# Expert layers of a fused attention and mixture-of-experts kernel: two experts per row, shared sum bank, pair sums on VectorE

## The chip, the cores and the metric
The kernel runs on one core of a Trainium2 chip. The metric is device time in microseconds of one execution, as the median of several runs. The core has five engines with queues of their own, which run their instructions in order: TensorE (PE; its weight loads are listed as PEld), VectorE (DVE), ScalarE (ACT), GpSimd (POOL) and SyncE (SP, which here only issues DMAs). TensorE writes its results to eight PSUM banks.

## The reference, cut to what matters
For each of 16 images: a feature map (64 channels, 128 by 128) is sampled on a 32 by 32 grid; each of the 1024 points makes queries and eight sampling offsets, gathers eight interpolated points, and attends over them. The 1024 results and 128 text tokens (1152 tokens of 64 channels) go through a linear recurrence, and then through a mixture of 16 experts, which is where the change lies:

```python
h2 = h + recurrence(layernorm(h))
x2 = layernorm(h2)
weight = top2_softmax(x2 @ gate_w + gate_b)        # two of 16 experts per token
out = h2 + sum over e of weight[:, e] * ((silu(x2 @ w1[e]) * (x2 @ w2[e])) @ w3[e])
```

All 16 experts are computed for every token; weights of unchosen experts are zero.

## The kernel before, in words
Every engine's program is a string of letters (`ORDER`, line 167), one string per engine, written out by hand for all 16 images; a letter is a kind of piece (`KINDS`, line 92), and `ARGS` (line 98) lists the pieces of one image in order. An engine walks through its own string, and semaphores tie the engines together. The order on TensorE, VectorE and ScalarE is therefore fixed, and a late piece holds up everything behind it on that engine. Work of three images is interleaved: A pieces load and turn the map of a later image, D pieces weight and project the gathered points of the next, and the expert pieces belong to the current one.

The 1152 tokens of an image are three groups of 384 (`GC`). Per group the expert pieces are:

- X (letter J), one per expert on TensorE, 48 per image: two first products, each as two matmuls of 384 columns (a high and a low part of the weights, lines 665 and 666), each product into one of three `bank_h` banks in rotation. ScalarE applies silu to the first product (line 855), VectorE multiplies that by the second product into `hid` (line 1064). `hid` has `HB` = 4 buffers.
- W (letter I), one per pair of experts, 24 per image: the second products of two experts go to the two halves of the partitions of `bank_o` (line 676). VectorE multiplies `bank_o` by the token weights of the pair, `wide`, into one of `SB` = 5 buffers `scaled` (line 1071). The next W waits until that product has read the bank.
- R (letter D): a matmul that broadcasts the weights of a pair over the partitions (line 703); ScalarE copies them into `wide` (line 895).
- Z (letter K), one per half group of four pairs, 6 per image: twelve transposes (three blocks of 128 tokens, four `scaled` buffers each) accumulate in a bank of their own, `bank_z` (line 686), which sums the four pairs.
- M2 (letter q): VectorE adds the two halves of `bank_z` (two experts of each pair) to `h2` or to the running output `ob` (lines 1083 and 1084).

Other pieces that the text names: D1 (letter k, line 1172) multiplies gathered points by interpolation weights on VectorE, D2 (letter l, line 758) transposes them, D3 (letter m, line 768) makes keys and values; S1, S2 and S3 are the attention's softmax on VectorE, P7 and P8 the choice of experts. GpSimd issues the gathers (line 606).

Of the kernel before, what the change touches and what calls it, by code (L numbers as in the profile page):

```python
# [57 lines left out]
HB = 4  # L58
PAIRS = NE // 2
HALF = PAIRS // 2  # L60
SB = 5
# [19 lines left out]
def grid():  # L81
# [80 lines left out]
    ("X", "pe"): [(i, j) for i in range(3) for j in range(16)],  # L162
# [16 lines left out]
        "aJaJaIBJDJDIlDJKDJIDlDJmDJIDmtJluJIvJlJImJKmxJIlJzaJlIJmaJmBIaDJlDJIDalDJaDmJDKDIDmtJauJlIaJlvIJamJb",
        "mbJIbbJbbxbJKIblJzIlJcmJdJmBIJDlJDIDeDlDJmDJKDIDmtJluJIJlvhJiImJamJaIJxaJKIJzaIJaaJJaaIBJDJDIlDJKDJI",  # L180
        "DlDJmDJIDmtJluJIvJlJImJKmxJIlJzaJlIJmaJBmIDaJDlDJIDalDJaDmJDKDItmJuaJlIaJlvIJamJbmbJIbbbJbxbJKIblJzI",
        "lJcmJdJmBIJDlJDIDeDlDJmDJKDIDmtJluJIJlvhJiImJamJaIJxaJKIJzaIJaaJJaaIBJDJDIlDJKDJIDlDJmDJIDmtJluJvIJl",
        "JImJKmxJIlJzaJlIJmaJBmIDaJDlDJIDalDJaDmJDKDItmJuaJlIaJlvIJamJbmbJIbbbJbxbJKIblJzIlJcmJdJmBIJDlJDIDeD",
# [1139 lines left out]
```

## Time and profile before
| | |
|---|---|
| median of 3 runs | 2185.52 us (2184.48 to 2186.85) |
| profiled execution, its own time | 2186.57 us |
| its span, first to last instruction | 2184.7 us |
| busy: TensorE, VectorE, ScalarE, GpSimd | 2018.6, 1778.5, 1182.2, 1507.9 us |
| mean granted TensorE clock | 0.972 of full speed |

The page of the profile lists busy time by engine, a strip of tenths over 40 equal slices, the chain of work that ended last, and the costliest groups of instructions. Matmuls are pipelined: their recorded durations overlap, so the sum of a group's durations is more than its busy time, and the distance between two starts is what a matmul costs in a run of them. fp32 matmuls of a W are recorded as two each.

### The profile page before, as it was taken

How to read it: one execution, taken by the hardware profiler on the slowest of the kernel's cores; microseconds unless marked ns; L12 is line 12 of the kernel's file. 1: busy time of each engine (PE TensorE's matmuls, PEld its weight loads, DVE VectorE, ACT ScalarE, POOL GpSimd, SP SyncE). 2: the span in 40 equal slices, each digit the busy share in tenths (PEclk: the TensorE clock that was granted, in tenths of full speed). 3: DMA queues.
4: the chain of work that ended last, by engine and by line, in shares of the span. 5: the costliest groups of instructions: out<-in, count | busy, mean ns of one | idle time of the engine just before them, and what ended most of it. 6: DMA issues, size and time to landing. Idle time of an engine off the chain costs nothing.

```text
span 2184.7 us, 42403 instructions
## 1 busy us (share of the span) xinstructions
PE 2018.6 (92%) x13713; PEld 1526.5 (70%) x13713; DVE 1778.5 (81%) x4342; ACT 1182.2 (54%) x3048; POOL 1507.9 (69%) x1753
## 2 busy tenths in 40 slices
PE   3468999999999999999999999999999999999988
PEld 1356767777677777777777676767777677777755
DVE  0357888988889898888989888898988888898885
ACT  1135556556555655555565555556555565654543
POOL 0587877687786867768686877867687786868600
PEclk9679999999999999999999999999999999999999
DMA  7978556476675646666564666756466665522200
GB/s 209 273 202 225 157 142 186 118 195 175 178 194 138 183 122 181 179 178 195 135 180 119 189 180 180 195 141 183 118 190 168 185 195 155 164 86 75 67 3 7
DMA packets 363306, 346.60 MB, mean 159 GB/s; under 512 B 49488, under 2 KB 313808, under 8 KB 362960
## 3 DMA queue, kind: packets, MB, share of 16 engines
q1 hardware_dynamic: 313936, 209.60, 35.8%
q0 software_dynamic: 49152, 134.28, 21.1%
q8 instruction: 113, 1.85, 0.4%
q14 instruction: 105, 0.86, 0.1%
HBM read 205.90 MB, written 137.89 MB: 157 GB/s over the span
## 4 chain that ended last, share of the span: by engine, by line
PE 68%; DVE 12%; POOL 10%; issue 7%; ACT 2%; DMA 0%; DVEq 0%; ACTq 0%; POOLq 0%
PE bank_h L665 11%; PE bank_o L676 11%; PE bank_h L666 9%; PE bank_d L758 9%; PE bank_d L768 9%; POOL gath L606 8%; PE bank_z L686 4%; PE bank_p L703 4%; PE bank_a L780 2%; DVE hid L1064 2%; DVE v_sb L1200 2%; PE bank_p L722 2%; DVE v_sb L1207 1%; POOL rest L613 1%; PE bank_p L721 1%
## 5 line engine op out<-in xcount | busy, mean ns | idle before, releaser
L606 POOL DMA_INDIRECT gath<-table,idx x1024 | 1129.4, 1103 | 257.1 <-issue 239.4
L665 PE MATMUL bank_h<-xsplit,w 128*128 128x384 f32 x1536 | 587.6, 383 | 26.3 <-DVE hid L1064 24.4
L666 PE MATMUL bank_h<-xsplit,w 128*128 128x384 f32 x1536 | 521.9, 340 | 0.0
L855 ACT ACTIVATE silu<-bank_h 128x384 f32<-128x384 f32 x768 | 382.1, 498 | 234.6 <-PE bank_h L666 232.8
L1064 DVE TENSOR_TENSOR hid<-silu,bank_h 128x384 f32<-128x384 f32 x768 | 419.5, 550 | 78.9 <-ACT silu L855 71.4
L665 PEld LDWEIGHTS bank_h<-xsplit,w 128*128 128x128 f32 x1536 | 293.7, 191 | 138.2 <-issue 81.3
L1172 DVE TENSOR_TENSOR wsam<-gath,cw 128x1024 f32<-128x1024 f32 x256 | 312.6, 1221 | 45.7 <-PE bank_d L758 27.8
L676 PE MATMUL bank_o<-hid,w_sb 128*64 128x384 f32 x1536 | 336.6, 517 | 11.0 <-DVE scaled L1071 10.0
L758 PE MATMUL bank_d<-eye,wsam 128*128 128x128 f32 x2048 | 276.9, 279 | 30.7 <-DVE wsam L1172 28.6
L666 PEld LDWEIGHTS bank_h<-xsplit,w 128*128 128x128 f32 x1536 | 294.3, 192 | 2.4
L758 PEld LDWEIGHTS bank_d<-eye,wsam 128*128 128x128 f32 x2048 | 237.5, 144 | 68.4 <-DVE wsam L1172 44.1
L768 PE MATMUL bank_d<-w_kv,samT 128*128 128x256 f32 x1024 | 276.8, 393 | 6.1 <-ACT v_sb L915 3.8
L895 ACT COPY wide<-bank_p 128x384 f32<-128x384 f32 x384 | 185.0, 482 | 154.4 <-PE bank_p L703 153.5
L626 POOL TENSOR_SCALAR lns<-lns 128x3 f32<-128x3 f32 x96 | 45.7, 476 | 303.9 <-ACT lnsq L861 300.3
L780 PE MATMUL bank_a<-eye,xin 128*128 128x128 f32 x1024 | 172.5, 295 | 60.7 <-ACT pixmaj L930 28.5
L1071 DVE TENSOR_TENSOR scaled<-bank_o,wide 128x384 f32<-128x384 f32 x384 | 212.1, 552 | 12.5 <-PE bank_o L676 8.6
L768 PEld LDWEIGHTS bank_d<-w_kv,samT 128*128 128x128 f32 x1024 | 181.8, 192 | 52.4 <-issue 24.8
L613 POOL MEMSET rest<- 1x400 f32 x512 | 215.9, 422 | 0.2
L930 ACT COPY pixmaj<-bank_a 128x512 f32<-128x512 f32 x256 | 150.5, 588 | 119.8 <-PE bank_a L780 117.2
L780 PEld LDWEIGHTS bank_a<-eye,xin 128*128 128x128 f32 x1024 | 129.1, 150 | 96.2 <-issue 57.8
L1178 DVE TENSOR_TENSOR k_sb<-k_sb,q_sb 128x256 f32<-128x256 f32 x256 | 107.8, 421 | 102.4 <-ACT v_sb L915 102.0
L911 ACT COPY k_sb<-bank_d 128x256 f32<-128x256 f32 x256 | 95.3, 372 | 155.6 <-PE bank_d L768 155.0
(159 smaller groups left out, 2675.0 us busy)
## 6 DMA issues: line engine op xcount, KB each, us to landing
table<-pixmaj SPq DMA_DIRECT2D x80, 1024.0 KB, 12.3
xin<-x_dram SPq DMA_DIRECT2D x256, 256.0 KB
table<-pixmaj SPq DMA_DIRECT2D x32, 960.0 KB
table<-pixmaj SPq DMA_DIRECT2D x16, 1088.0 KB
gath<-table,idx POOLq DMA_INDIRECT x1024
out_dram<-ob SPq DMA_DIRECT2D x48, 96.0 KB, 7.0
interp_sb<-interp_dram SPq DMA_DIRECT2D x1, 1024.0 KB, 5.3
wide<-w_dram SPq DMA_DIRECT2D x2, 512.0 KB, 8.5
```

The lines of the kernel that those rows point to most:

```text
L606: pool.indirect_dma_start(out=gath[buf][:, p, :, :].rearrange("p a c -> p (a c)"), out_offset=None, in_=table[par], in_offset=bass.Indirec ...
L613: nc.gpsimd.memset(rest[:], 0.0).then_inc(rested, 1)
L665: mm(bank[:, 0:GC], w12[:, e, which, 0, :], xsplit[gp][:], start=True, stop=False)
L666: mm(bank[:, 0:GC], w12[:, e, which, 1, :], xsplit[gp][:], start=False, stop=True).then_inc(ready, 1)
L676: last = mm(bank_o[C * h:C * (h + 1), 0:GC], w3_sb[:, 2 * q + h, :], hid[:, (2 * n + h) % HB, :], start=True, stop=True)
L758: last = mm(bank_d[:, 128 * (2 * f + pair):128 * (2 * f + pair + 1)], wsam[:, corner, 2 * pair:2 * pair + 2, :].rearrange("p n c -> p (n c)"),
L768: last = mm(bank_d[:, 256 * i:256 * (i + 1)], samT[:, 2 * f + i, :], w_kv[:], start=True, stop=True)
L780: last = mm(bank_a[:, 128 * r:128 * (r + 1)], xin[u % 2][:, HW * (4 * (c % 2) + r):HW * (4 * (c % 2) + r + 1)], eye[:], start=True, stop=T ...
L855: nc.scalar.activation(silu[e % 2][:], bank_h[r][:, 0:GC], ACT.Silu).then_inc(silu_done, 1)
L1064: tt(hid[:, n % HB, :], silu[e % 2][:], bank_h[r][:, 0:GC], ALU.mult).then_inc(hid_done, 1)
L1071: tt(scaled[n % SB][:], bank_o[:, 0:GC], wide[:, q, :], ALU.mult).then_inc(eo_scaled, 1)
L1172: tt(wsam[:].rearrange("p a n c -> p n a c"), gath[j % GB][:, 4 * f:4 * f + 4, :, :], spread(w, 3, C), ALU.mult).then_inc(weighted, 1)
```

## The change
Five edits go together.

1. `bank_h` has four banks instead of three; an expert of even number uses banks 0 and 1, one of odd number 2 and 3. The first product waits for the silu of the expert two before it, the second for that expert's `hid`.
2. A piece X on TensorE is now two experts in a row, eight matmuls; ScalarE and VectorE keep one piece per expert.
3. `bank_z` is gone: the sums Z are written to `bank_o`, between the second products of one half group and those of the next. The first W of a half therefore waits for M2 of the half before (`mix_v`).
4. VectorE adds the scaled outputs in pairs: an even pair goes into one of two buffers `paired`, an odd one into `odd`, and an add puts both into `paired`. Z has six transposes instead of twelve.
5. `HB` is 6 instead of 4 (`hid`); `SB` is 2 instead of 5 (`paired`).

The order strings are written anew (one line of TensorE and of VectorE, from the middle, is shown for each; letters are given above). Besides TensorE, where X has half as many letters, the engines keep the number of letters of each kind.

```diff
-HB = 4
+HB = 6
-SB = 5
+SB = 2
...
     "pe": (
-        "mxJIlJzaJlIJmaJBmIDaJDlDJIDalDJaDmJDKDItmJuaJlIaJlvIJamJbmbJIbbbJbxbJKIblJzIlJcmJdJmBIJDlJDIDeDlDJmD",
+        "JaBmIDaJDlIDaJDlDaKDmDImDJtaluIaJlvIamJbmbIbbbbJxbKblJIzlIcJmIBmDdJDlIDeDlDJDmDKmDJItluIlJvhIimJmIaa",
...
     "dve": (
-        "JjImJymJnIEJxJqIFJzJGIAJJsIkJJIktJuqJIkJmJImnJkJvwIJkJIymJqmxnJIkJzJIAJmkJsImnkJJItkuJmJqImnJEJkIFJv",
+        "EJxJqFIJzJGIAJJsIkJJIktJuJqkJJImImnJJkIvwJJkyImJJmqnxkJIzJIAJkmJsImnJkItJuJkqmImnJEJkFIJvwJIGmJmynJI",
...
-        scaled = [sb(f"scaled{i}", [128, GC]) for i in range(SB)]
+        paired = [sb(f"paired{i}", [128, GC]) for i in range(SB)]
+        odd = sb("odd", [128, GC])
...
-        bank_h = [ps(f"bank_h{i}") for i in range(3)]
+        bank_h = [ps(f"bank_h{i}") for i in range(4)]
-        bank_o, bank_z = ps("bank_o"), ps("bank_z")
+        bank_o = ps("bank_o")
...
                     if kind == "X":
-                        g, e = args
+                        g, first = args
...
-                        if e == 0:
+                        if first == 0:
                             pe.wait_ge(x2_split, NGRP * b + g + 1)
-                        for which, ready in ((0, h1_ready), (1, h2x_ready)):
-                            r = (2 * (NE * g + e) + which) % 3
-                            bank = bank_h[r]
-                            if which == 0:
-                                wait(pe, hid_done, n - 1)
-                            else:
-                                wait(pe, silu_done, n)
-                            mm(bank[:, 0:GC], w12[:, e, which, 0, :], xsplit[gp][:], start=True, stop=False)
-                            mm(bank[:, 0:GC], w12[:, e, which, 1, :], xsplit[gp][:], start=False,
-                               stop=True).then_inc(ready, 1)
+                        for e in (first, first + 1):
+                            n = SLOTS * b + NE * g + e
+                            for which, ready, free in ((0, h1_ready, silu_done), (1, h2x_ready, hid_done)):
+                                bank = bank_h[2 * (e % 2) + which]
+                                wait(pe, free, n - 1)
+                                mm(bank[:, 0:GC], w12[:, e, which, 0, :], xsplit[gp][:], start=True, stop=False)
+                                mm(bank[:, 0:GC], w12[:, e, which, 1, :], xsplit[gp][:], start=False,
+                                   stop=True).then_inc(ready, 1)
...
                         pe.wait_ge(hid_done, 2 * n + 2)
                         wait(pe, eo_scaled, n)
+                        if q % HALF == 0:
+                            wait(pe, mix_v, 2 * (n // HALF))
...
                         pe.wait_ge(eo_scaled, n + HALF)
-                        wait(pe, mix_v, 4 * (NGRP * b + g) + 2 * half)
+                        pe.wait_ge(eo_paired, (n + HALF) // 2)
                         for k in range(GT):
-                            for q in range(HALF):
-                                last = mm(bank_z[:, 128 * k:128 * (k + 1)], scaled[(n + q) % SB][:, 128 * k:128 * (k + 1)],
-                                          eye[:], start=q == 0, stop=q == HALF - 1, is_transpose=True)
+                            for q in range(0, HALF, 2):
+                                last = mm(bank_o[:, 128 * k:128 * (k + 1)], paired[(n + q) // 2 % SB][:, 128 * k:128 * (k + 1)],
+                                          eye[:], start=q == 0, stop=q == HALF - 2, is_transpose=True)
...
-                        wait(dve, mix_ready, (n - SB) // HALF + 1)
-                        tt(scaled[n % SB][:], bank_o[:, 0:GC], wide[:, q, :], ALU.mult).then_inc(eo_scaled, 1)
+                        if q % 2:
+                            dve.wait_ge(eo_paired, n // 2)
+                        else:
+                            wait(dve, mix_ready, (n // 2 - SB) // 2 + 1)
+                        mine = odd if q % 2 else paired[n // 2 % SB]
+                        tt(mine[:], bank_o[:, 0:GC], wide[:, q, :], ALU.mult).then_inc(eo_scaled, 1)
+                        if q % 2:
+                            dve.wait_ge(eo_scaled, n + 1)
+                            even = paired[n // 2 % SB]
+                            tt(even[:], even[:], odd[:], ALU.add).then_inc(eo_paired, 1)
...
-                        both = bank_z[:, 0:GC].rearrange("p (k h c) -> p k h c", k=GT, h=2)
+                        both = bank_o[:, 0:GC].rearrange("p (k h c) -> p k h c", k=GT, h=2)
```

## Rows read from the trace of the kernel before
**Rows 1.** The page: busy time by engine, and TensorE's tenths over 40 slices.
```profile
PE 2018.6 (92%) x13713; PEld 1526.5 (70%) x13713; DVE 1778.5 (81%) x4342; ACT 1182.2 (54%) x3048; POOL 1507.9 (69%) x1753
...
PE   3468999999999999999999999999999999999988
```

**Rows 2.** The page: the chain that ended last, shares by engine.
```profile
PE 68%; DVE 12%; POOL 10%; issue 7%; ACT 2%; DMA 0%; DVEq 0%; ACTq 0%; POOLq 0%
```

**Rows 3.** The timeline, VectorE: one instruction in two following images (start us, us).
```profile
1016.15 2.23 DVE L1200 TENSOR_TENSOR v_sb<-v_sb,score 128x2048 f32<-128x2048 f32 x1
...
1143.87 2.23 DVE L1200 TENSOR_TENSOR v_sb<-v_sb,score 128x2048 f32<-128x2048 f32 x1
```

**Rows 4.** Windows over one image: length; PE, PEld, DVE, ACT, POOL busy (instructions); clock; DMA.
```profile
961.00:982.20 21.20, 21.20 (x126) 16.02 (x127) 16.09 (x30) 10.47 (x30) 17.16 (x22) 1.00 0.70 208
982.20:1003.40 21.20, 21.20 (x141) 17.12 (x140) 19.30 (x54) 12.84 (x37) 15.35 (x19) 1.00 0.38 94
1003.40:1024.60 21.20, 21.20 (x182) 15.79 (x184) 16.90 (x31) 14.64 (x35) 18.34 (x20) 1.00 0.95 257
1024.60:1045.80 21.20, 21.00 (x205) 16.44 (x194) 19.32 (x53) 10.24 (x28) 17.95 (x22) 1.00 0.59 182
1045.80:1067.00 21.20, 21.20 (x130) 16.45 (x129) 18.29 (x51) 12.54 (x35) 7.24 (x8) 1.00 0.09 24
1067.00:1088.20 21.20, 17.19 (x97) 12.69 (x95) 20.32 (x54) 12.89 (x29) 17.65 (x22) 0.92 0.91 240
sum 127.20, PE 122.99 PEld 94.52 DVE 110.22 ACT 73.61 POOL 93.68; mean PE 20.50 PEld 15.75 DVE 18.37 ACT 12.27 POOL 15.61
```

**Rows 5.** The chain in order of time (start us, us, what), around one sum.
```profile
1090.41 0.17 PE bank_h L666
1090.59 1.31 PE bank_z L686 x12
```

**Rows 6.** Groups by form: TensorE and its weight loads (busy, mean ns | idle before).
```profile
L665 PE MATMUL bank_h<-xsplit,w 128*128 128x384 f32 x1536 | 587.6, 383 | 26.3 <-DVE hid L1064 24.4 <-ACT silu L855 1.6
L666 PE MATMUL bank_h<-xsplit,w 128*128 128x384 f32 x1536 | 521.9, 340 | 0.0
...
L686 PE MATMUL bank_z<-eye,scaled 128*128 128x128 f32 x1152 | 143.2, 274 | 1.2 <-DVE scaled L1071 0.7
...
L665 PEld LDWEIGHTS bank_h<-xsplit,w 128*128 128x128 f32 x1536 | 293.7, 191 | 138.2 <-issue 81.3 <-DVE hid L1064 45.7 <-ACT silu L855 3.7
```

**Rows 7.** Groups by form: VectorE.
```profile
L1064 DVE TENSOR_TENSOR hid<-silu,bank_h 128x384 f32<-128x384 f32 x768 | 419.5, 550 | 78.9 <-ACT silu L855 71.4 <-DVE dispr L1154 0.3 <-issue 0.2
L1172 DVE TENSOR_TENSOR wsam<-gath,cw 128x1024 f32<-128x1024 f32 x256 | 312.6, 1221 | 45.7 <-PE bank_d L758 27.8 <-DMA gath<-table,idx 16.9
...
L1084 DVE TENSOR_TENSOR ob<-bank_z,ob 128x192 f32<-128x192 f32 x96 | 34.3, 358 | 3.3
...
L1052 DVE TENSOR_TENSOR x2n<-lnx,lns 128x384 f32<-128x384 f32 x48 | 26.7, 556 | 13.8 <-POOL lns L629 13.3
...
L1083 DVE TENSOR_TENSOR ob<-bank_z,h 128x192 f32<-128x192 f32 x48 | 16.9, 353 | 3.5 <-PE bank_z L686 3.4
...
L1146 DVE TENSOR_TENSOR disp<-iota_e,top_f 128x48 f32<-128x48 f32 x48 | 10.0, 208 | 1.7
```

**Rows 8.** Windows: the halves of the sixth window, and the last 85 us.
```profile
1067.00:1077.60 10.60, 9.83 (x66) 7.48 (x62) 10.33 (x27) 7.74 (x14) 9.04 (x12) 1.00 0.73 172
1077.60:1088.20 10.60, 7.36 (x32) 5.21 (x33) 9.99 (x28) 5.15 (x17) 8.61 (x11) 0.84 1.09 308
...
2100.00:2185.00 85.00, 77.86 (x413) 50.23 (x412) 54.17 (x145) 36.79 (x94) 3.14 (x6) 0.99 0.03 6
```

**Rows 9.** The timeline in the sixth window, TensorE (idle before, releaser in brackets).
```profile
1078.68 0.45 PE L665 MATMUL bank_h<-xsplit,w 128*128 128x384 f32 x1 [0.95 <-DVE hid L1064]
...
1084.68 0.52 PE L666 MATMUL bank_h<-xsplit,w 128*128 128x384 f32 x1
...
1085.00 0.52 PE L665 MATMUL bank_h<-xsplit,w 128*128 128x384 f32 x1
```

More of the change, by code:

```diff
@@ L161 @@
     ("W", "dve"): [(i, j) for i in range(3) for j in range(8)],
-    ("X", "pe"): [(i, j) for i in range(3) for j in range(16)],
+    ("X", "pe"): [(0, 0), (0, 2), (0, 4), (0, 6), (0, 8), (0, 10), (0, 12), (0, 14), (1, 0), (1, 2), (1, 4), (1, 6), (1, 8), (1, 10), (1, 12), (1, 14), (2, 0), (2, 2), (2, 4), (2, 6), (2, 8), (2, 10), (2, 12), (2, 14)],
     ("X", "act"): [(i, j) for i in range(3) for j in range(16)],
@@ L179 @@
[L179 to L183, printed above, removed]
@@ new lines @@
+        "ImJmxKlJIzalImJaBmIDaJDlIDaJDlDaKDmDImDJtaluIaJlvIamJbmbIbbbJbxbKblzJIlcmIJBmIDdDJlDIDeDlDJDmDKmtJIu",
+        "lIJlvhIimJmIaaxJaKazJIaaIaJaIBJDIlDJDKlDJDIDmDImDJtluIvJlImJmxKlJIzalImJamBIDaJDlIDaJDlDaKDmDImDJtal",
+        "uIaJlvIamJbmbIbbbbxbJKblzJIlcIJmBImDdJDlDIDeDlDJDmDKmtJIulIJlvhIimJmIaaxJaKazJIaaIaJaIBJDIDlDJDKlDJD",
+        "IDmDImtJulvIJlImJmxKlJIzalImJamBIaDJDlDIDalDJDamDKmDJItaluIaJlvIambbbmJIbbbxbJbKlJIzlIcJmIdBmJDlIDeD",
+        "lDJDmDKmDJDItluIJlvhIimJmIaaxJaKazJIaaIaJaIBJDIlDJDKlDJDIDmDImDJtluIvJlImJmxKlJzalImIJaBmIDaJDlIDaJD",
@@ new lines @@
+        "lDaKDmDImDJtaluIaJlvIamJbmbIbbbbxbJKblzJIlcIJmBImDdJDlDIDeDlDJDmDKmtJIulIJlvhIimJmIaaxJaKazJIaaIaJaI",
+        "BJDIDlDJDKlDJDIDmDImtJulvIJlIJmxKmJIlzaIlJmaIBmDaJDlDIDalDJDamDKmDJItaluIaJlvIamJbmbIbbJbbxbKblJIzlI",
+        "cJmImBdJDlIDeDlDJDmDKmDJDItluIJlvhIimJmIaaxJaKazJIaaIJaaIBJDIlDJDKlDJDIDmDImDJtluIvJlImJmxKlJIzalIaJ",
+        "mIBmDaJDlDIDalDJDamDKmDJItaluIaJlvIambbbmJIbbbxbJbKlJIzlIcJmIdBmJDlDIDeDlDJDmDKJDmItluIlJvhIimJmIaax",
+        "JaKazJIaaIaJaIBJDIDlDJDKlDJDIDmDImtJulvIJlImJmxKlJIzalImJamBIaDJDlDIDalDJDamDKmDIJtaluIaJlvIamJbmbIb",
@@ new lines @@
+        "bbbxJbKblJIzlIcJmIdBmDJDlDIDeDlDJDmDKmtJIulIJlvhIimJmIaaxJaKazJIaaIJaaIBJDIDlDJDKlDJDIDmDImtJulvIJlI",
+        "mJmxKlJIzalImJamBIaDJDlDIDalDJDamDKmDJItaluIaJlvIambbbmJIbbbbxblJKzlJIcJImBdmIDJDlDIDeDlDJDmDKmtJuIl",
+        "IJlvhIimJmIaaxJaKazJIaaIaJaIBJDIDlDJDKlDJDIDmDImtJulvIJlImJmxKlJIzalImJaBmIDaJDlIDaJDlDaKDmDImDJtalu",
+        "IaJlvIamJbmbIbbbbxJbKblzcJIldIJmBImDJDlDIDeDlDJDmDKJtmIulIJlvhIimJmIaaxJaKazJIaaIaJaIBJDIlDJDKlDJDID",
+        "mDImDJtluIvJlImJmxKlJzalImJIaBmIDaJDlIDaJDlDaKDmDImDJtaluIaJlvIamJbmbIbbbbJxbKblJIzlIcJmImBdJDlIDeDl",
@@ new lines @@
+        "JJaBmDaJsJDDaJJDlDaDmDmDJJtaEuaJJlawmJJmJJxbJJlzcJJmmBdJsJDDDlDJJDmDmDJJDgtuJJlhwmJJmaaxJJaEaJJzaaaJ",
+        "JaBJsJDDJJDlDJJDDmDmDJJtuJJwlJJmxmJJazlJJmaBmDaJsDJDDalDJJDamDmDJJtaEuaJJlamJJwmJJxbJJlzcJJmdBmDJsDJ",
+        "DDDlDJJDmDJJtmguJJlhwmJJmxJJEJJzJJBJsJDDDJJDlDJJDDmDmtJJuJwJlmJJmxJJlzmJJmBDDJsJDlDJJDmDmDJJDtEuJJlm",
+        "wJJmxJJJJlzmJJBmDsDJJDlDJJDmDmDJJDtuJJlwmJJmJJxEJJzJJBJsJDDJJDDJJDDJJDDJJtuJJwJJxJJzBJsJDDJJDDJJDDJJ",
+        "DDJJtuJJwJJxJJzBJJDDJJDDJJDDJJDDJJJJJJJJ",
@@ L264 @@
+        "CrpHpCrppCppCrppCrppCHrppCppCrppCrpHpCrppCppCrppCrpHpCrppCppCrppCrppCHrppCppCrppCrpHpCrppCppCrppCrpp",
+        "CHrppCppCrppCrpHpCrppCppCrppCrpHpCrppCppCrppCrHCrrrrrrrr",
     ),
@@ L997, in setup_phases @@
                 step(ts(c_st[:], c_st[:], col[:, 13:14], None, ALU.mult))
-                nc.vector.memset(scaled[0][:, 0:8], 0.0).then_inc(setup_done, 1)
+                nc.vector.memset(odd[:, 0:8], 0.0).then_inc(setup_done, 1)
             def setup_rot():
```

149 lines of the change are left out of this document (65 added, 84 removed).

## The prediction
> **What bounds the kernel now.** I read the page's head first. TensorE is busy 92% of the span, VectorE 81%, and the tenths show TensorE at nine from the fifth slice of 54.6 us to the last but two [rows 1]. The chain of waits says the same: 68% of it is TensorE, 12% VectorE [rows 2]. A share of the whole span hides stretches with other limits, so next come windows over one image. The same VectorE instruction starts at 1016.15 and 1143.87 us, so an image takes 127.7 us [rows 3]; six windows of 21.2 us cover one [rows 4]. Five of them have TensorE full (21.0 to 21.2 of 21.2). The sixth is different: TensorE 17.19, VectorE 20.32. In all six TensorE has 122.99 us and VectorE 110.22. How full can VectorE get? In the half window from 1067.0 it is busy 10.33 of 10.60, or 97% [rows 8]; I take that as full. So TensorE sets the pace in most of the image, VectorE in a last part, and VectorE's spare time is about 13 us per image.
>
> **The change part by part.** Durations come from the profiled execution: span 2184.7, its own time 2186.57, about 1.1 us above the median of 2185.52.
>
> *Sums (Z).* Twelve transposes per half group become six. The chain shows one such run of 12 taking 1.31 us [rows 5], so six save 0.655; 96 halves: 63 us of TensorE. (Half of that group's busy time would be 72 [rows 6]; the chain's figure leaves out the drain that overlaps the next work, so I take it.)
>
> *Two experts per row (X).* A row of matmuls that follows other work starts with a weight load that nothing hides. The first line of an expert costs 587.6 us of busy time, the second, whose load is always hidden, 521.9 [rows 6]; the 65.7 us between them are 768 starts. Half of the starts go: 33 us. From the loads' side the bound is higher: the load stood idle 138.2 us ahead of L665 [rows 6], and half is 69. Some of what is freed returns where two other pieces now meet, so I take 45, nearer the lower end.
>
> *Four banks.* They replace a rotation of three. Waits of L665 on earlier products are 26.3 us in all [rows 6], and most of these are VectorE being late with hid, which still has to finish before the bank is used again. I take 0; bounds 26 less to 26 more.
>
> *Pair adds.* They are new on VectorE: 192 of 128x384, both inputs in SBUF. The nearest rows are L1052, of that very size, at 556 ns, and L1084 at 358 ns for half the size [rows 7]: I take 0.556. Each waits for the product ahead of it on its own engine; the linked small operations show 1.7 us of idle for 48, or 35 ns [rows 7]. Together 192 x 0.591 = 113 us. Nothing leaves VectorE: products, hid and the two output adds keep their number.
>
> *Sharing bank_o.* The sums now land in the second products' bank. Within TensorE's order this adds a wait: the first W of each half waits for M2, two adds of 0.355 [rows 7], and everything behind it on TensorE queues too; Z waits for the last pair add. bank_z let W run ahead. I cost it at nothing where the written order puts work in between (for example K l D J D I: a transpose group, two broadcasts and a whole two-expert row between sum and next W). Without that cover it costs M2 and what stands ahead of it in VectorE's queue: 0.71 to 1.9 us a half, 68 to 180 us. I take 0 on the path, and the upper part becomes a rival.
>
> *Six hid buffers* let experts run two further ahead of W; no wait on them shows now, so 0. The paired buffers are reused behind a sum that W has waited for already: 0. ScalarE, GpSimd and SP keep their instructions and DMAs; a few letters move. Their bound is the wait on gathered rows, 16.9 us [rows 7], either way; I take 0.
>
> **The sum.** TensorE loses 108 us, 6.7 per image; VectorE gains 113, 7.1 per image. Taken as TensorE's alone that would be -5%. It isn't: at 110.2 + 7.1 = 117.3 us VectorE passes TensorE's 116.3. I go through the six windows [rows 4] with 1.18 us more VectorE and 1.12 less TensorE in each; a window cannot become shorter than its VectorE time over 0.97. First, third and fifth: 20.08 each (the fifth is just at VectorE's limit, 20.07). Second: (19.30 + 1.18) / 0.97 = 21.1. Fourth: the same, 21.1. Sixth, paced by VectorE already: 21.2 + 1.18 = 22.4. Sum 124.9 for 127.2: 2.3 us less per image. From 218 to 2100 us there are 14.7 images: 35 us. The last 85 us have TensorE 77.86 and VectorE 54.17 [rows 8]; there the whole saving of one image counts, some 6 us. The start is limited by loads and the first gathers: 0. Total 41 us: 2186.6 - 41 = 2146 for the profiled execution, 2145 against the median.
>
> The width of a window is a choice: it says how far a late stretch can be made up. If nothing is smoothed and both terms count in full, an image is 7.1 - 6.7 = 0.4 longer, 6 us in all. If all is smoothed, an image takes 117.3 / 0.97 = 120.9, 6.3 less: 93 + 6 = 99 us, 2087. The order on VectorE keeps its interleaving, so I stay between, with 21 us.
>
> **The rivals.**
> *Full smoothing.* The longer reach of six buffers and four banks lets TensorE run through VectorE's long operations. For it: 13 us of spare time per image. Against: the order of queues is fixed, and the sixth window shows the engines failing to overlap. 2090 us.
>
> *An exchange without gain.* Every stretch with VectorE over 90% gives back what TensorE saved; the change does not do what its smaller sums promise. For it: windows two, four and six. 2186 us.
>
> *Slower: the shared bank.* The place is the first W after each sum. In the sixth window TensorE stands 0.95 us for a hid product queued on VectorE [rows 9]; M2 would stand in that same queue. If an M2 has one gather product (1221 ns) and one hid (550 ns) [rows 7] ahead of it without cover, a half loses 1.77 us against 1.12 saved: 96 x 0.65 = 62 more, 2247 us. It decides from 1.12 us of bare wait per half. Against it is the written distance.
>
> *Slower: the clock.* After TensorE's idle time in the sixth window the granted clock of its second half is 0.84 [rows 8], which is 3.4 us at 1.2 instead of 2.4 GHz, and first matmuls there follow each other by 0.32 us instead of 0.17 [rows 9, 5]: 1.7 us of TensorE work lost. If windows two and four now idle as the sixth does, two more such falls per image cost 3.4 x 14.7 = 50 us over my forecast: 2195. The Trainium skill, "TensorE: Matmul & The Clock Gate", section "Why this matters for your kernels", warns of this: TensorE should have no long idle gaps between bursts of matmuls, or its clock drops back. By that rule this change, which takes work from TensorE and gives it to the engine it waits for, is the wrong way round. The sixth window agrees; the fourth, with TensorE at 21.00, kept 1.00.
>
> **How the numbers follow.** Forecast 0.48 (its own range 2115 to 2172), full smoothing 0.12, exchange 0.12, shared bank 0.17, clock 0.11. Faster 0.60, same 0.12, slower 0.28, where same is within 0.2% (4.4 us), about what runs of this kernel can tell. The range 2098 to 2205 takes in forecast, exchange and clock, and leaves out about half of full smoothing and most of the shared bank, a bit under 0.2.
>
> **What would show it.** Sums of 576 transposes and some 72 us busy; the first-line and second-line times of X some 33 us apart instead of 66; a new group of 192 adds at 0.55 to 0.56 us; VectorE near 1892 us, 88% of the span; TensorE near 1910, 89%. Waits of TensorE on hid, on scaled products and on M2 would grow. Wrong if W's wait after a sum appears with over 1 us a half, if the adds are much dearer than 0.556, if the clock's mean falls well under 0.97 in the middle, or if TensorE is still full everywhere.

## The result and the profile after

The changed kernel is slower: 2212.94 us (median of 6 runs) against 2185.36 us for the kernel before on the same chip, a ratio of 1.0124 [1.0111, 1.0137]. The forecast was 2145, range 2098 to 2205. The profiled execution has a span of 2209.4 us and a mean granted clock of 0.960 (0.972 before).

The page after: busy time by engine, TensorE's tenths, the chain of waits [rows 1, 2].

```profile
PE 1970.8 (89%) x13137; PEld 1487.0 (67%) x13137; DVE 1862.0 (84%) x4534; ACT 1191.1 (54%) x3048; POOL 1515.3 (69%) x1753
...
PE   2468889999998999999999998999999999989988
...
POOL 32%; PE 29%; DVE 23%; issue 13%; ACT 1%; DMA 1%; DVEq 0%; POOLq 0%; ACTq 0%
```

TensorE is busy for 48 us less, VectorE for 84 more. TensorE's share of the chain has fallen from 68% to 29%, VectorE's has risen from 12% to 23%, and GpSimd, whose work is the same, has gone from 10% to 32%.

Groups by form after, TensorE [rows 6] (L661 and L662 are the two lines of X, L674 is W, L684 Z, L734 the transposes of the normalised tokens, P6):

```profile
L661 PE MATMUL bank_h<-xsplit,w 128*128 128x384 f32 x1536 | 561.5, 366 | 1.7 <-DVE hid L1062 1.5
L662 PE MATMUL bank_h<-xsplit,w 128*128 128x384 f32 x1536 | 528.3, 344 | 0.0
L674 PE MATMUL bank_o<-hid,w_sb 128*64 128x384 f32 x1536 | 342.3, 524 | 54.1 <-DVE paired L1073 25.3 <-DVE odd L1073 23.6 <-DVE ob L1090 4.1
...
L684 PE MATMUL bank_o<-eye,paired 128*128 128x128 f32 x576 | 80.3, 276 | 7.7 <-DVE paired L1077 7.1
...
L734 PE MATMUL bank_p<-eye,x2n 128*128 128x128 f32 x144 | 27.2, 302 | 26.4 <-DVE x2n L1050 26.3
```

The same view, VectorE [rows 7]:

```profile
L1077 DVE TENSOR_TENSOR paired<-paired,odd 128x384 f32<-128x384 f32 x192 | 107.3, 559 | 6.6
...
L1050 DVE TENSOR_TENSOR x2n<-lnx,lns 128x384 f32<-128x384 f32 x48 | 26.7, 556 | 37.5 <-POOL lns L628 37.5
```

Z and the adds have the sizes forecast: 63 us less, and 559 ns each. X's two lines are 33 us apart instead of 66, as forecast, but together they have only 19.7 us less, not 45: the first lost 26.1, and the second gained 6.4. New are three waits: W for the product of the W before it (48.9 of its 54.1 us, 11.0 in all before), P6 for `x2n` (26.3, before 2.8), and `x2n` for the norm that GpSimd makes (37.5, before 13.3 [rows 7]).

Six windows over one image after, beginning where those of [rows 4] begin in theirs (length; PE, PEld, DVE, ACT, POOL busy with instructions; clock, DMA share, GB/s):

```profile
970.70:992.20 21.50, 21.50 (x122) 15.33 (x121) 17.08 (x33) 11.54 (x31) 17.19 (x21) 0.94 0.67 204
992.20:1013.70 21.50, 20.96 (x129) 16.82 (x130) 19.75 (x55) 12.56 (x34) 18.40 (x22) 1.00 0.36 98
1013.70:1035.20 21.50, 21.13 (x159) 15.88 (x161) 19.28 (x36) 15.63 (x37) 18.50 (x20) 1.00 0.90 252
1035.20:1056.70 21.50, 18.00 (x199) 14.51 (x198) 18.15 (x52) 9.03 (x26) 18.18 (x22) 1.00 0.59 179
1056.70:1078.20 21.50, 21.46 (x128) 16.27 (x127) 19.06 (x49) 12.04 (x34) 5.26 (x7) 1.00 0.05 14
1078.20:1099.70 21.50, 17.35 (x98) 12.87 (x97) 20.64 (x58) 12.28 (x24) 17.97 (x21) 0.92 0.86 232
```

By the forecast's rule a stretch is as long as the fuller of TensorE and VectorE. The fourth window breaks it: 18.00 and 18.15 of 21.5, both idle. GpSimd's 18.18 there are not a free 15% either, since 3.3 us more go by between its gathers, as issue time that isn't counted as busy: together 21.5, the whole window.

The timeline after, first inside that window (VectorE, GpSimd, TensorE in order of time), then GpSimd from the last gather of an image to the first of the next:

```profile
1035.23 0.42 DVE L1184 TENSOR_TENSOR k_sb<-k_sb,q_sb 128x256 f32<-128x256 f32 x1
...
1035.65 0.96 POOL L605 DMA_INDIRECT gath<-table,idx  x1 [0.30 <-issue]
...
1037.40 0.88 POOL L628 TENSOR_TENSOR lns<-lns,neghalf 128x3 f32<-128x3 f32 x1
...
1038.31 0.56 DVE L1050 TENSOR_TENSOR x2n<-lnx,lns 128x384 f32<-128x384 f32 x1 [2.66 <-POOL lns L628]
...
1038.92 0.55 PE L734 MATMUL bank_p<-eye,x2n 128*128 128x128 f32 x3 [2.66 <-DVE x2n L1050]
...
1055.81 0.94 POOL L605 DMA_INDIRECT gath<-table,idx  x1 [0.30 <-issue]
...
1057.54 1.88 POOL L628 TENSOR_TENSOR lns<-lns,neghalf 128x3 f32<-128x3 f32 x1
1062.04 1.67 POOL L620 TENSOR_TENSOR off_s<-off_s,neghalf 128x8 f32<-128x8 f32 x1 [2.62 <-DVE off_s L1229]
1076.88 0.20 POOL L625 TENSOR_SCALAR lns<-lns 128x3 f32<-128x3 f32 x1 [13.17 <-ACT lnsq L859]
...
1078.63 1.12 POOL L605 DMA_INDIRECT gath<-table,idx  x1 [0.62 <-DVE idx L1258]
```

The norm stands behind a gather in GpSimd's queue; VectorE waits 2.66 us for the norm, and TensorE as long for VectorE. Below, an image's GpSimd time is split into a gather phase (start of the first of its 64 gathers to the end of the last) and a pause (from there to the next image's first gather; 21.9 us here). Both are means over nine images, the fifth to the thirteenth: before 110.4 + 16.5 = 126.9 us, after 107.2 + 21.7 = 128.9. The sum is the time of an image whoever sets the pace; it says where GpSimd's part of an image goes, and no more.

That loop could be read before. GpSimd's groups in the kernel before (busy, mean ns | idle before):

```profile
L606 POOL DMA_INDIRECT gath<-table,idx x1024 | 1129.4, 1103 | 257.1 <-issue 239.4 <-DVE idx L1252 16.7 <-DVE wsam L1172 1.0
L613 POOL MEMSET rest<- 1x400 f32 x512 | 215.9, 422 | 0.2
L629 POOL TENSOR_TENSOR lns<-lns,neghalf 128x3 f32<-128x3 f32 x96 | 90.0, 938 | 8.0
L626 POOL TENSOR_SCALAR lns<-lns 128x3 f32<-128x3 f32 x96 | 45.7, 476 | 303.9 <-ACT lnsq L861 300.3
L621 POOL TENSOR_TENSOR off_s<-off_s,neghalf 128x8 f32<-128x8 f32 x16 | 27.8, 1736 | 67.3 <-DVE off_s L1223 66.9
```

Busy time and issue time are 1129.4 + 239.4 + 215.9 + 90.0 + 45.7 + 27.8 = 1748 us, 109.3 per image. And its timeline at the end of an image:

```profile
1047.31 0.95 POOL L606 DMA_INDIRECT gath<-table,idx  x1 [0.30 <-issue]
...
1048.65 1.69 POOL L621 TENSOR_TENSOR off_s<-off_s,neghalf 128x8 f32<-128x8 f32 x1
1062.92 0.19 POOL L626 TENSOR_SCALAR lns<-lns 128x3 f32<-128x3 f32 x1 [12.58 <-ACT lnsq L861]
...
1064.66 1.12 POOL L606 DMA_INDIRECT gath<-table,idx  x1 [0.62 <-DVE idx L1252]
```

From the end of the offsets' power (L621, piece B1) to the next first gather 14.3 us pass, a way through other engines; after it is 14.9. One norm of GpSimd's own runs in that time, 0.19 + 0.85 = 1.0 us, and is in the 109.3 already. So by estimate an image was hardly to be had under 109.3 + 14.3 - 1.0 = 122.6 us with this queue. It took 127, a slack of 4.4, and the forecast's windows asked for 2.3 of them, with every piece arriving in time.

GpSimd's string is rewritten like the others. At the end of an image the last gather stood between a norm and the offsets' power (letters `soe`); now it comes ahead of both (`ose`). L620 now stands right behind a norm, and it has to wait for VectorE as well, 2.62 us here. Busy and issue time are 109.6 us per image after; on the same reckoning that order needs 109.6 + 2.6 + 14.9 - 1.0 = 126.1 us, more than the 124.9 of the forecast.

### The profile page after: what moved, and what is told of

It reads as the page before. It is cut to its first block, busy times and chain, and to the rows that moved or that the text cites. A ratio compares the mean times of both kernels' runs of the same rounds, so it can differ in the third digit from the quotient of the medians.

```text
span 2209.4 us, 41440 instructions
## 1 busy us (share of the span) xinstructions
PE 1970.8 (89%) x13137; PEld 1487.0 (67%) x13137; DVE 1862.0 (84%) x4534; ACT 1191.1 (54%) x3048; POOL 1515.3 (69%) x1753
## 4 chain that ended last, share of the span: by engine, by line
POOL 32%; PE 29%; DVE 23%; issue 13%; ACT 1%; DMA 1%; DVEq 0%; POOLq 0%; ACTq 0%
POOL gath L605 25%; PE bank_h L661 5%; POOL rest L612 4%; PE bank_h L662 4%; PE bank_o L674 4%; PE bank_d L756 4%; DVE hid L1062 4%; PE bank_d L766 3%; POOL lns L628 2%; DVE wsam L1178 2%; PE bank_p L701 2%; DVE v_sb L1213 2%; DVE odd L1073 1%; PE bank_o L684 1%; DVE paired L1073 1%
## 5 line engine op out<-in xcount | busy, mean ns | idle before, releaser
L605 POOL DMA_INDIRECT gath<-table,idx x1024 | 1146.7, 1120 | 255.3 <-issue 237.9
L661 PE MATMUL bank_h<-xsplit,w 128*128 128x384 f32 x1536 | 561.5, 366 | 1.7 <-DVE hid L1062 1.5
L662 PE MATMUL bank_h<-xsplit,w 128*128 128x384 f32 x1536 | 528.3, 344 | 0.0
L853 ACT ACTIVATE silu<-bank_h 128x384 f32<-128x384 f32 x768 | 368.6, 497 | 170.8 <-PE bank_h L662 163.8
L1062 DVE TENSOR_TENSOR hid<-silu,bank_h 128x384 f32<-128x384 f32 x768 | 409.2, 549 | 21.3 <-ACT silu L853 13.0
L674 PE MATMUL bank_o<-hid,w_sb 128*64 128x384 f32 x1536 | 342.3, 524 | 54.1 <-DVE paired L1073 25.3
L1178 DVE TENSOR_TENSOR wsam<-gath,cw 128x1024 f32<-128x1024 f32 x256 | 312.5, 1221 | 44.3 <-DMA gath<-table,idx 21.4
L661 PEld LDWEIGHTS bank_h<-xsplit,w 128*128 128x128 f32 x1536 | 299.6, 195 | 35.6 <-issue 26.2
L662 PEld LDWEIGHTS bank_h<-xsplit,w 128*128 128x128 f32 x1536 | 299.5, 195 | 1.4
L625 POOL TENSOR_SCALAR lns<-lns 128x3 f32<-128x3 f32 x96 | 37.4, 390 | 283.0 <-ACT lnsq L859 278.5
L674 PEld LDWEIGHTS bank_o<-hid,w_sb 128*64 128x64 f32 x1536 | 79.2, 137 | 150.3 <-issue 138.2
L701 PE MATMUL bank_p<-dispT,sel 128*128 128x384 f32 x384 | 158.3, 412 | 6.8 <-ACT wide L893 5.6
```

The costliest lines, as they stand in the source:

```text
L605: pool.indirect_dma_start(out=gath[buf][:, p, :, :].rearrange("p a c -> p (a c)"), out_offset=None, in_=table[par], in_offset=bass.Indirec ...
L661: mm(bank[:, 0:GC], w12[:, e, which, 0, :], xsplit[gp][:], start=True, stop=False)
L662: mm(bank[:, 0:GC], w12[:, e, which, 1, :], xsplit[gp][:], start=False, stop=True).then_inc(ready, 1)
L674: last = mm(bank_o[C * h:C * (h + 1), 0:GC], w3_sb[:, 2 * q + h, :], hid[:, (2 * n + h) % HB, :], start=True, stop=True)
L701: mm(bank_p[:, 0:GC], sel[:, 128 * q:128 * (q + 1)], dispT[:], start=True, stop=True).then_inc(wide_ready, 1)
L853: nc.scalar.activation(silu[e % 2][:], bank_h[r][:, 0:GC], ACT.Silu).then_inc(silu_done, 1)
```

## The experiments

Each ratio is against the kernel before on the same chip (2187.0 to 2187.4 us). "Half-rate" is the time at a granted clock of 0.5 in the profiled run, which is 2 x (1 - mean clock) x span but for rounding: before 126 us, after 177.

**The parts, first in the old order.** Pair sums alone: edit 4 of the change on the kernel before, `bank_z` kept.

```diff
-                            for q in range(HALF):
+                            for q in range(0, HALF, 2):
...
+                            tt(even[:], even[:], odd[:], ALU.add).then_inc(eo_paired, 1)
```

> The kernel before with the pair adds alone: own bank for sums, three banks, one expert per row, four hid buffers, old order; six transposes per sum, 192 adds on VectorE. Load theory: VectorE paces the last part of each image and gets 113 us, TensorE is let off 63: 2200 to 2235 us. Order theory: the adds are harmless in the old order, and TensorE, which is full, gains part of 63: 2150 to 2186 us. Shared-bank theory: as the order theory, 2150 to 2186 us.

2190.83 us, 1.0019 [1.0007, 1.0032]: no gain. The same adds, but twelve transposes as before, each `paired` buffer read twice:

```diff
+                            for q in range(HALF):
+                                last = mm(bank_z[:, 128 * k:128 * (k + 1)], paired[(n + q) // 2 % SB][:, 128 * k:128 * (k + 1)],
```

> The kernel before with the 192 adds on VectorE and no saving on TensorE: own bank for sums, twelve transposes (each paired buffer taken twice, so the output counts pairs double), three banks, old order. Load theory with a large share on the path, as the run with small adds suggests (33 of 75 us): 2225 to 2245 us, that is, the six transposes less were worth some 40 us to the run with pair sums alone. If added VectorE work is mostly hidden in the old order: 2190 to 2205 us, and the six transposes less were worth little.

2230.64 us, 1.0201 [1.0183, 1.0219]. So 113 us more on VectorE cost 43 us (38%), and six transposes less, 63 us on TensorE, bring back 40. The exchange is even. Part of both is the clock's: half-rate is 165 us here, 104 with pair sums alone and 126 before, so up to 19 of the 43 and 30 of the 40. With one add per half, and nine transposes:

```diff
+                            for q in range(3):
+                                last = mm(bank_z[:, 128 * k:128 * (k + 1)], ring[(3 * n // HALF + q) % SB][:, 128 * k:128 * (k + 1)],
```

> The kernel before with pair sums for the first two pairs of each half alone: 96 adds on VectorE instead of 192, nine transposes a sum instead of twelve; own bank for sums, three banks, one expert per row, old order; four ring buffers and one odd one. The runs so far price 192 adds in the old order at 43 us and six transposes less at 40. Even prices give half of each, -20 + 22: 2185 to 2192 us. If VectorE's price rises with its load, as the run with half-width adds hints (11 us for the first half, 23 for the second), the first 96 adds cost some 15 us and the last pair's scaled product needs no add ahead of the sum: 2172 to 2183 us, under the kernel before.

2190.72 us, 1.0017 [1.0008, 1.0026]: even again. The shared bank alone, in the old order (four M2s of VectorE moved so that it can run):

```diff
+                        if q % HALF == 0:
+                            wait(pe, mix_v, 2 * (n // HALF))
...
+                                last = mm(bank_o[:, 128 * k:128 * (k + 1)], scaled[(n + q) % SB][:, 128 * k:128 * (k + 1)],
```

> The kernel before with sums and second products in one bank, and with the wait of the first W of each half for M2; three banks for first products, one expert per row, twelve transposes, five scaled buffers, the old order but for four output adds that are moved ahead of a product on VectorE. In the old order a W stands directly behind each sum. Shared-bank theory, as my prediction priced it bare: 0.7 to 1.9 us a half, 2250 to 2360 us. If TensorE finds cover or VectorE has the M2 done at once: 2187 to 2210 us.

2270.96 us, 1.0392 [1.0374, 1.0411]. W in the groups by form:

```profile
L678 PE MATMUL bank_o<-hid,w_sb 128*64 128x384 f32 x1536 | 335.5, 514 | 91.7 <-DVE ob L1085 79.2 <-DVE scaled L1072 11.3 <-DVE hid L1065 0.8
```

Without the new order each half loses 84 / 96 = 0.87 us, inside the bounds of 0.71 to 1.9 that the prediction gave. Four banks added to this, one expert per row as before:

```diff
+                            bank = bank_h[2 * (e % 2) + which]
+                            wait(pe, free, n - 1)
```

> The run with the shared bank alone, with four banks for first products (banks by the expert's parity) and nothing else: old order, one expert per row, twelve transposes. TensorE's waits for hid ahead of first products were 19 us there. If the four banks are worth their own waits: 2250 to 2268 us. If they do nothing without two experts in a row: 2268 to 2275 us. If they, and not the new order, make up for the shared bank (the run without adds is at 2195): under 2220 us.

2270.05 us, 1.0380 [1.0364, 1.0396]: without the rows they are worth nothing. And the new order without them (one expert per piece, `bank_z` kept, no adds):

```diff
-HB = 4
+HB = 6
...
+        "aDJJDIDJJlDImDJJmDIlDJJDIaKaalammalJJIaltJJumvImJJlIxaIalzJJmKamBalDbbJJDIDJJDIDlDJJDmDImtJJulvIbbJJ",
```

> The kernel before in the new written order: own bank for sums, three banks in rotation, no pair adds, twelve transposes per sum (even pairs counted double, odd ones left out), the two experts of a row as two pieces side by side, six hid buffers, which that order needs. Engine work is that of before. Order theory: 2200 to 2225 us. Load and shared-bank theories: 2165 to 2192 us, as before or better, since experts side by side save some weight loads.

2305.63 us, 1.0535 [1.0518, 1.0553]. TensorE, groups by form:

```profile
L667 PE MATMUL bank_h<-xsplit,w 128*128 128x384 f32 x1536 | 592.2, 386 | 77.0 <-ACT silu L857 66.4 <-DVE hid L1066 2.4
```

Two experts next to each other wait for a bank's silu when three banks rotate; the fourth bank is what the row needs, and with it such waits are 1.7 us in all.

**How much the adds cost in the changed kernel.** The add cut to 8 columns, then to 192, then left out (twelve transposes again):

```diff
+                            tt(even[:, 0:8], even[:, 0:8], odd[:, 0:8], ALU.add).then_inc(eo_paired, 1)
```

> The changed kernel with its pair add cut from 384 to 8 columns; every wait, sum and piece of the order stays. The rest of the odd pairs' outputs is left out of the sums. VectorE loses about 192 x 0.39 = 75 us. If VectorE's added work is the cause (load theory), the time falls by some 40 to 75 us, to 2140 to 2175 us, under the kernel before. If the new written order or the shared bank makes the waits, the adds are mostly hidden beside them: 2195 to 2213 us.

```diff
+                            tt(even[:, 0:192], even[:, 0:192], odd[:, 0:192], ALU.add).then_inc(eo_paired, 1)
```

> The changed kernel with pair adds of 192 columns instead of 384 (the other half of the odd pairs' outputs is left out). VectorE loses 192 x 0.2 = 38 us. If the price of VectorE's work is even: halfway between the run with 8 columns and the changed kernel, 2194 to 2200 us. If it sets in at a point where VectorE is full: nearer one of the ends, under 2188 or over 2206 us.

```diff
+                            for q in range(HALF):
+                                last = mm(bank_o[:, 128 * k:128 * (k + 1)], paired[(n + q) // 2 % SB][:, 128 * k:128 * (k + 1)],
```

> The changed kernel with no pair add, and with twelve transposes per sum again, each paired buffer taken twice (odd pairs are left out of the output, even ones count double). Two experts per row, four banks, the shared bank, six hid buffers and the new order stay. TensorE gets 63 us back, VectorE loses 113. Load theory: 2150 to 2180 us, no slower than before, since only the 45 us of TensorE saved by rows are left beside an unburdened VectorE. Order theory: 2195 to 2215 us. Shared-bank theory: 2200 us or more, since the wait for M2 stands behind a longer sum.

2179.40, 2190.01 and 2195.50 us: 0.9963 [0.9949, 0.9977], 1.0014 [1.0002, 1.0025], 1.0036 [1.0023, 1.0049]. Without the adds the new order is still 8 us slower than the kernel before, where the prediction had 45 less for its rows. GpSimd has 20% of its chain, and its gather phase and pause are 105.9 + 22.0 us: the longer pause comes with the new order, not with the adds. The first half of the add costs 11 us, the second 23; half-rate time goes 126, 148, 177. GpSimd's busy time goes the same way, 1490.6, 1501.3 and 1515.3 us, with gathers of 1101, 1105 and 1120 ns; that the adds cost time by way of GpSimd is not shown by this, as each figure is from one profiled execution. The adds on GpSimd, in the kernel before with pair sums:

```diff
+                    elif kind == "Y":
...
+                        nc.gpsimd.tensor_tensor(even[:], even[:], odd[n % 2][:], ALU.add).then_inc(eo_paired, 1)
```

> The kernel before with pair sums whose adds GpSimd makes: own bank for sums, six transposes, three banks, one expert per row, old order; each sum stands about 1.8 us of TensorE work later, and the output adds 1.8 us of VectorE work later, since GpSimd answers late; three paired and two odd buffers. If VectorE's load was what cancelled the 63 us of TensorE: 2140 to 2170 us. If GpSimd's adds are slow beside its gathers, or the sums wait for them: 2190 us or more.

2311.25 us, 1.0581 [1.0552, 1.0611], the worst of all, with 12 x 1.03 us more per image in GpSimd's queue: its gather phase is 118.2 us (110.4 before), the image 134.7. The kernel loses 124 us. That does not single out GpSimd's queue: GpSimd stood 182 us waiting for odd products, the sums stand later on TensorE, and VectorE, without the adds, was busy for 1932.6 us (1778.5 before), since, among others, its instructions with two SBUF inputs took longer (last section). It shows that the adds are dearer on GpSimd, and not by which engine.

**Is it the letter of the norm?** The norm's piece on GpSimd one gather piece earlier for two of three groups:

```diff
-        "ooowooooooosewooooooosoooooowoooooosooooooowoooooosewooooooosoooooowoooooosooooooowoooooosewooooooos",
+        "oowoooooooosewooooooosooooowooooooosoooooowooooooosewooooooosooooowooooooosoooooowooooooosewooooooos",
```

> The changed kernel with one thing moved in GpSimd's order: the second layer norm's two small operations stand one gather piece (two gathers and a pause, some 2.8 us) earlier for the second and third group of tokens. In the changed kernel TensorE stood 26 us for the normalised tokens that wait for them, before 3.5. If the written order is a main cause of the loss, most of these 23 us come back: 2188 to 2202 us. If VectorE's load is the cause and that wait only stands where another would: 2206 to 2216 us. A gather that comes later instead could make it slower.

2231.65 us, 1.0207 [1.0187, 1.0227]: slower still, so this theory fell. P6's wait did fall, from 26.4 to 12.5 us, but W's rose from 54.1 to 76.6, and most of the increase is for M2 (4.1 to 24.9):

```profile
L674 PE MATMUL bank_o<-hid,w_sb 128*64 128x384 f32 x1536 | 341.3, 522 | 76.6 <-DVE paired L1073 26.0 <-DVE ob L1090 24.9 <-DVE odd L1073 24.5
...
L734 PE MATMUL bank_p<-eye,x2n 128*128 128x128 f32 x144 | 24.9, 283 | 12.5 <-DVE x2n L1050 12.5
```

The fifth to the thirteenth image take 128.7 us each, as in the changed kernel; the loss lies in images before and behind them. With half the adds on top:

```diff
+                            for q in range(3):
+                                last = mm(bank_o[:, 128 * k:128 * (k + 1)], (*paired, odd)[q][:, 128 * k:128 * (k + 1)],
```

> The changed kernel with one add per half (first two pairs; the second pair's two products go to the sum unpaired), nine transposes, and the small operations of the norm one gather piece earlier as in the run beside it. VectorE loses 56 us, TensorE gets 31 back. By the slopes so far (23 us for the last 39 of VectorE, 40 us for 63 of TensorE): 2213 - 32 + 20 = 2201 us, less what the moved norm gives; 2180 to 2202. Under 2183 it would beat both kernels.

2220.64 us, 1.0165 [1.0150, 1.0179]: 11 us under the run before it, and still slower than the changed kernel.

**Are W's new waits the loss?** The changed kernel with `bank_o` made free:

```diff
-                        wait(pe, eo_scaled, n)
-                        if q % HALF == 0:
-                            wait(pe, mix_v, 2 * (n // HALF))
...
+                        tt(mine[:], wide[:, q, :], wide[:, q, :], ALU.mult).then_inc(eo_scaled, 1)
...
+                        link(mix, tt(ob[gp][:], base, base, ALU.add))
```

> The changed kernel with the second products' bank made free for all: VectorE's products by wide, and its two output adds, take their inputs from SBUF instead of the bank (same sizes and numbers, other values, so the output is not the reference's), and W waits neither for the product before it nor for M2. 'The bank is what the change loses': in the changed kernel W stands idle for 54 us, so about 2160 us, ratio 0.987 to before. 'VectorE's order paces TensorE': W's idle time goes, the wait comes back at X, P6 or the next hid, and the time stays within 12 us of the changed kernel, 2200 to 2213. In both the half-rate clock time is to be read: if it falls with the waits, from 61 us in the 1250 of the middle towards 20, part of the gain is the clock's.

2225.48 us, 1.0169 [1.0156, 1.0182]. TensorE, groups by form (L671 is W, L688 the transposes of the chosen experts' weights, L731 P6):

```profile
L671 PE MATMUL bank_o<-hid,w_sb 128*64 128x384 f32 x1536 | 339.5, 523 | 0.3 <-DVE hid L1059 0.3
...
L688 PE MATMUL bank_p<-eye,dispr 128*64 128x128 f32 x144 | 28.1, 310 | 58.1 <-DVE dispr L1157 57.5
...
L731 PE MATMUL bank_p<-eye,x2n 128*128 128x128 f32 x144 | 26.3, 294 | 38.3 <-DVE x2n L1047 38.3
```

W's 54 us are gone, and 56 have come up where TensorE waits for the norm and the choice of experts (26.4 and 13.8 us after). The gathers are longer here, 1145 ns against 1120, some 26 us more in GpSimd's queue, so this run alone does not clear the bank. Only M2's wait taken away (its adds read SBUF), then both without the adds, then both in the kernel before:

```diff
-                        if q % HALF == 0:
-                            wait(pe, mix_v, 2 * (n // HALF))
```

> The changed kernel with only the output adds M2 taking their inputs from SBUF (the output is not the reference's), so that the first W of a half waits for its predecessor's product and no longer for M2. 'The shared bank costs on the path', as in the old order (+84 us): 30 us or more less than the changed kernel, 2180. 'The written order covers it', as predicted: nothing to 8 us less (the wait shows as 4.1 us), 2205 to 2213.

> The changed kernel without pair adds (twelve transposes again, each paired buffer read twice) and with the bank made free as in the first of these runs; the output is not the reference's. If W's waits are what the new order loses without the adds, 42 us less than the run without adds (2195.5): some 2153. If the waits only move, 2185 to 2196. The difference to the first of these runs is what the adds cost where W waits for nothing: 17 us if the bank has no part in their price, under 5 if it has.

> The control: the kernel before with the same two inputs taken from SBUF and W's wait for the product before it left out; the output is not the reference's. W stood idle there for 11 us: 2174 to 2187, ratio 0.995 to 1.000 in both theories. If it is well under 2174, taking inputs from SBUF has a gain of its own, which has to come off the other three.

2217.41, 2205.10 and 2191.35 us: 1.0127 [1.0111, 1.0143], 1.0090 [1.0072, 1.0107], 1.0020 [1.0011, 1.0029]. None is faster for the wait that it has lost. The last is the control: taking inputs from SBUF costs 4 us there, though its gathers grew as much (1136 ns, 1103 before); in the changed kernel, where GpSimd has 41% of the chain, it is 10 by the ratios. The cleaner pair is the third against the run without adds: W's 43.7 us of waits are gone, the gathers are 1101 ns against 1094, and the time is 10 us longer. So in the new order W's waits are not what the time hangs on. Between the first and the third lie 20 us, the price of the adds where W waits for nothing; with W's waits it was 17, so the runs give the bank no part in it.

**Is it GpSimd's queue?** In the nine runs of the new order with four banks and memsets, the changed kernel's among them, GpSimd has 20 to 41% of the chain; in those of the old order, its own adds apart, 4 to 14%. No memsets between its gathers, in the changed kernel and in the one before:

```diff
-RESTS = 1
+RESTS = 0
```

> The changed kernel without GpSimd's 512 small memsets between gathers (422 ns each, 10% of GpSimd's time). 'GpSimd's order has become one of the things that pace the kernel': its gathers are 25% of the chain of waits now, and the chain goes through them into the norm that TensorE's P6 waits for, so shorter gaps between gathers bring 10 to 30 us of the 27 back, 2183 to 2203. 'VectorE and the clock alone': within 5 us of the changed kernel, 2208 to 2218. If the memsets keep gathers from colliding with each other or with VectorE, gathers lengthen (mean 1120 ns now) and it is no faster, or slower.

> The control: the kernel before without the same memsets. GpSimd is 10% of its chain: 2180 to 2190, ratio 0.997 to 1.002, in both theories; a gain as large as in the run with the changed kernel would mean that the memsets simply cost time everywhere.

| | us | ratio to before | gather phase + pause | TensorE busy | half-rate |
|---|---|---|---|---|---|
| before | 2187.00 | 1 | 110.4 + 16.5 | 2018.6 | 126 |
| before, no memsets | 2175.70 | 0.9947 [0.9933, 0.9961] | 108.7 + 17.7 | 2016.1 | 117 |
| after | 2212.94 | 1.0124 [1.0111, 1.0137] | 107.2 + 21.7 | 1970.8 | 177 |
| after, no memsets | 2162.81 | 0.9886 [0.9871, 0.9902] | 102.6 + 22.8 | 1948.0 | 129 |

The changed kernel gains 50 us, the kernel before 11. In the changed kernel the gathers' mean is as it was (1123 ns, before this edit 1120), and so is VectorE's `hid` (548 and 549), so the gain is room in GpSimd's queue. In the kernel before, the gathers went from 1103 to 1073 ns, and it gained only 11. (The changed kernel's time stands beside 2185.36 us for the kernel before; by the ratios its gain is 52.) The page's chain and two groups of the changed kernel without memsets:

```profile
PE 61%; DVE 26%; issue 9%; POOL 2%; ACT 2%; DMA 1%; DVEq 0%; POOLq 0%; ACTq 0%
```

```profile
L674 PE MATMUL bank_o<-hid,w_sb 128*64 128x384 f32 x1536 | 337.8, 518 | 50.5 <-DVE odd L1073 24.1 <-DVE paired L1073 23.8 <-DVE ob L1090 1.5
...
L734 PE MATMUL bank_p<-eye,x2n 128*128 128x128 f32 x144 | 24.9, 282 | 9.5 <-DVE x2n L1050 9.5
```

GpSimd falls from 32% to 2% of the chain and P6's wait from 26.4 to 9.5 us, while W still waits 50.5 (9.4 in the kernel before without memsets): W's wait was not what made the change a loss. This version computes the whole reference and is the fastest of all that ran. It beats the kernel before by 24 us, and the kernel before without memsets by 12.9, which is what the change is worth once GpSimd has room.

**Expectations that missed.** The small add (2179.40), the half add (2190.01) and pair sums alone (2190.83) fell between their ranges. Dearer than every range were the new order with three banks (2305.63), half the adds (2220.64), the free bank (2225.48), M2's wait taken away (2217.41), the free bank without adds (2205.10) and the control of these (2191.35). Both runs without memsets gained more than expected, the changed kernel 20 us more than its best range.

## Why the prediction was wrong

- **Z and the adds:** right in size (63 us, and 192 x 0.593 us with the idle time ahead of them).
- **X at 45 us, the loads' side included:** too large, and taken as path. The two lines have 19.7 us less, 26.0 with the memsets left out of both kernels; 49 of the 138.2 us on the loads' side were waits for hid and silu [rows 6]. Without the adds the new order is 8 us slower than before, not 45 faster. TensorE's busy time fell by 48 us (68 without memsets in both kernels), not 108.
- **Four banks at 0, hid at 0:** The first products' waits fell from 26.3 to 1.7, which the 0 did not foresee, and the whole kernel was no faster for it. The banks are worth nothing alone, but the rows need them.
- **The shared bank at 0 on the path:** held in the new order. M2's wait shows as 4.1 us, and taking it away gains nothing; in the old order it would have cost 84. The rival built on it did not come to pass.
- **The sum by windows** is the step that failed: it made each stretch as long as the fuller of TensorE and VectorE ("a window cannot become shorter than its VectorE time over 0.97") and left out a third in-order queue. GpSimd stood at nothing, with the wait on gathered rows as its bound; that wait rose only from 16.9 to 21.4 us, while the wait for GpSimd's norm went from 13.3 to 37.5. GpSimd's 69% busy hid 239 us of issue time and a loop of at least some 122.6 us per image, against the 124.9 asked for. In the new order that loop needs some 126 and takes 128.9, because the pause grew by more than the gather phase shrank: +2.0 us an image where the forecast had -2.3. With room in GpSimd's queue the same kernel is 50 us faster.
- **VectorE's spare 13 us per image** would not take the adds for nothing: 38% of them was path even in the old order, with up to 19 of those 43 us the clock's.
- **The clock rival** has its mechanism in the trace (half-rate 126 to 177 us) but not where it was named: the windows two and four kept 1.00, and new is the 0.94 of the first. Nor is it the first cause: with the same adds and without memsets it is 129. TensorE's busy time for the same instructions then falls from 1970.8 to 1948.0, so some 23 of those 50 us at most are the clock's, and they went with the stalls. The Trainium skill, "TensorE: Matmul & The Clock Gate", section "Why this matters for your kernels", warns of idle gaps between bursts; the trace agrees: between 500 and 1750 us TensorE idled for 81.0 us in the changed kernel and for 64.8 without memsets.

Open: with GpSimd relieved the change brings 12.9 us, not 41. Against its control it has more idle time on TensorE (64.8 against 33.8 us between 500 and 1750), its W waits 50.5 us against 9.4, VectorE has 26% of its chain against 10%, and its pause is still 5 us longer; no run took these apart, and none freed the bank without the memsets. X's 19 to 25 us too many in the sum may be part of it. Nor was an order tried that puts the offsets' power ahead of the norm, so which part of the new order fills GpSimd's queue is argued from the timelines and not shown.

## What to carry to other kernels

Before taking a stretch to be as long as the fuller of two engines, add up busy and issue time of every in-order queue per period, with the round trip that it must wait out once: at 69% busy GpSimd had a few us of slack in an image. A wait that grows is no loss until a run without it is faster: W's 54 us went, and P6's 26 were halved, each without a gain. Where work moves between tightly coupled engines, relieve the queue whose work none of the edits changes and try the change again: here that turned +28 us into -24.

## What the runs showed of the hardware

A two-input add of 128x384 took 1033 ns on GpSimd and 559 on VectorE, and beside it VectorE became slower where both inputs lie in SBUF. Groups by form of the kernel with the adds on GpSimd:

```profile
L1116 DVE TENSOR_TENSOR h_sb<-h_sb,lnsq 128x192 f32<-128x192 f32 x48 | 34.7, 723 | 1.6
L1064 DVE TENSOR_TENSOR x2n<-lnx,lns 128x384 f32<-128x384 f32 x48 | 34.2, 713 | 28.9 <-POOL lns L640 28.9
```

They took 359 and 556 ns before; `hid`, with one input in PSUM, took 550 and now 548. The Trainium skill, "SBUF — State Buffer", section "Who interferes with whom", says that a VectorE instruction with two SBUF inputs contends with a GpSimd instruction that reads SBUF; the trace agrees.
